# First ids read from the input into registers, tile 1 mixed into other banks, and a new order on VectorE for the first two pairs

### Which function is being tuned?

```python
y = jnp.einsum('bct,bcd->bdt', x, weights[condition])   # x (64, 64, 1024), 16 matrices of 64 x 64
z = jnp.einsum('bsd,od->bso', y, W) + b                 # W 1024 x 1024
u = jnp.einsum('bsd,edr->ebsr', y, A)                   # 8 experts, rank 16
m = jnp.einsum('ebsr,ero,e->bso', u, B, p_scores)
gamma = jnp.minimum(0.5 * norm(z) / (norm(m) + 1e-6), 1.0)   # norms along the last axis
out = x + z + gamma * m
```

### Which lines change?

The first four ids are read from the input into registers, two on SyncE's and two on ScalarE's sequencer; SyncE loads x of tile 0 first, and the issues of W11 are shared by both. `mixer` is cleared by VectorE. There are 8 warm-up matmuls in place of 12. Tile 1 is mixed into the banks `m_ps`, and no longer waits for the reading of `mix_ps`. For pairs 0 and 1 the first residuals (whole tiles), s1 and s4 go from GpSimd to VectorE, as does the bias difference, and the lists of VectorE and ScalarE are put into another order, with the halves of T1 to T4 handled one by one. The repeated step is as before. The helpers `make_t1` to `make_t4` and `split_t` lose their loop over the halves g; `mix` and `split_y` take the bank as an argument.

```diff
-    WARM = 12
+    WARM = 8
...
+        def mixed_1(h):
+            return m_ps[:, h * H:(h + 1) * H].rearrange("p (k n) -> p k n", k=HC)
+
+
+        def first_condition(engine, t, q):
+            n = t * PER + q
+            return engine.value_load(condition.rearrange("(o n) -> o n", o=1)[:, n:n + 1], min_val=0, max_val=E - 1)
+
+        def first_mixer(t, q):
+            return mixer[q * C:(q + 1) * C, t, q * C:(q + 1) * C]
+
+        def cond_block(e):
+            return cond_w[:, bass.ds(e, 1), :].rearrange("c e d -> c (e d)")
...
-            for r in range(2):
-                sp.dma_start(x_in[:, r, :], x_tiles[r]).then_inc(x_loaded[r], 16)
-            load_w(W11)
+            sp.dma_start(x_in[:, 0, :], x_tiles[0]).then_inc(x_loaded[0], 16)
+            sp.wait_ge(mixer_zeroed, 1)
+            sp.dma_start(first_mixer(0, 0), cond_block(first_condition(sp, 0, 0))).then_inc(mixer_loaded[0], 16)
+            sp.dma_start(x_in[:, 1, :], x_tiles[1]).then_inc(x_loaded[1], 16)
+            sp.dma_start(first_mixer(1, 0), cond_block(first_condition(sp, 1, 0))).then_inc(mixer_loaded[1], 16)
+            load_w(W11, (2, 3))
             load_w(W12)
+            sp.dma_start(cond_ids[:, :], condition.rearrange("(o n) -> o n", o=1)).then_inc(ids_loaded, 16)
             load_w(W21)
             sp.dma_start(a_raw, a.rearrange("(k p) e r -> p k (e r)", p=P)).then_inc(a_loaded, 16)
             load_w(W22)
-            sp.dma_start(bias[:, 0:2, :], b.rearrange("(o h n) -> o h n", o=1, h=2).to_broadcast([P, 2, H])
-                         ).then_inc(bias_loaded, 16)
             sp.dma_start(p_col, p_scores.rearrange("(e o) -> e o", o=1).unsqueeze(1)
                          .to_broadcast([X, R, 1])).then_inc(p_loaded, 16)
             sp.dma_start(b_raw, bm.rearrange("e r o -> (e r) o")).then_inc(bm_loaded, 16)
+            sp.dma_start(bias[:, 0:2, :], b.rearrange("(o h n) -> o h n", o=1, h=2).to_broadcast([P, 2, H])
+                         ).then_inc(bias_loaded, 16)
             for r in range(2):
...
-            nc.gpsimd.memset(mixer[:, :, :], 0.0).then_inc(mixer_zeroed, 1)
+            nc.gpsimd.memset(squares[:, :], 0.0).then_inc(idle_set, 1)
             nc.gpsimd.memset(half, 0.5).then_inc(half_set, 1)
-            nc.gpsimd.memset(squares[:, :], 0.0).then_inc(idle_set, 1)
             pool.wait_ge(half_set, 1)
-            pool.wait_ge(bias_loaded, 16)
-            nc.gpsimd.tensor_tensor(bias[:, 2, :], bias[:, 0, :], bias[:, 1, :], ALU.subtract
-                                    ).then_inc(bias_difference_ready, 1)
 
             def step(i, first, last):
                 for j in range(2):
                     p = 2 * i + j
                     opening = first and j == 0
-                    if not opening:
+                    if first and j == 1:
+                        norm_z1(0)
+                        norm_m(0, 1)
+                        norm_z0(0)
+                    elif not opening:
                         norm_z1(p - 1)
                         residual1(p - 1, 2 * (1 - j) + 1)
                         norm_m(p - 1, 1)
...
                         norm_z0(p - 1)
                         residual0(p - 1, 1 - j, 1)
                         make_s4(p)
-                    residual0(p, j, 0)
                     if not opening:
+                        residual0(p, j, 0)
                         norm_m(p - 1, 0)
 
             steps(pool, step)
...
-            act.dma_start(cond_ids[:, :], condition.rearrange("(o n) -> o n", o=1)).then_inc(ids_loaded, 16)
+            act.wait_ge(mixer_zeroed, 1)
+            act.dma_start(first_mixer(0, 1), cond_block(first_condition(act, 0, 1))).then_inc(mixer_loaded[0], 16)
+            for k in range(2):
+                act.dma_start(raw11[:, k, :], w_blocks[W11][k]).then_inc(w_loaded[W11][k], 16)
+            act.dma_start(first_mixer(1, 1), cond_block(first_condition(act, 1, 1))).then_inc(mixer_loaded[1], 16)
             act.wait_ge(half_set, 1)
             nc.scalar.activation(table_out, half, ACT.Square).then_inc(table_loaded, 1)
-            act.wait_ge(ids_loaded, 16)
-            act.wait_ge(mixer_zeroed, 1)
-            for r in range(2):
-                load_mixer(r, r)
+            split_y(0, 0, 0)
+            split_w(W11, (0,))
+            split_y(0, 0, 1)
+            split_w(W11, (1, 2, 3))
             for h in range(2):
-                split_y(0, 0, h)
-            split_w(W11)
-            for h in range(2):
-                split_y(1, 1, h)
+                split_y(1, 1, h, mixed_1)
             split_w(W12)
             split_w(W21)
             act.wait_ge(a_loaded, 16)
             nc.scalar.copy(a_hi[:, :, :], a_raw).then_inc(a_hi_ready, 1)
             split_w(W22)
+            act.wait_ge(bm_scaled, 1)
+            nc.scalar.copy(b_hi[:, :], b_raw).then_inc(b_hi_ready, 1)
             square_z11(0, 0, True)
             split_u(0, True)
-            split_t(T4)
-            act.wait_ge(bm_scaled, 1)
-            nc.scalar.copy(b_hi[:, :], b_raw).then_inc(b_hi_ready, 1)
             for h in range(2):
                 split_y(2, 0, h)
                 copy_y(1, h, True)
-            split_t(T2)
+            split_t(T4, 0)
+            split_t(T4, 1)
+            split_t(T2, 0)
             for h in range(2):
                 split_y(3, 1, h)
+            split_t(T2, 1)
             square_z1(0, True)
-            split_t(T1)
             square_m1(0, True)
-            split_t(T3)
+            square_z12(0, 0, m_squared[1])
+            split_s(1, S2, True)
+            split_t(T1, 0)
+            split_t(T1, 1)
+            split_s(1, S3, True)
+            split_t(T3, 0)
+            split_t(T3, 1)
+            split_s(1, S1, True)
...
                     opening, closing = first and j == 0, last and j == 1
                     if opening:
                         continue
-                    split_s(p, S2, first)
-                    square_z12(p - 1, 1 - j, m_squared[1])
-                    for n in (S3, S1, S4):
-                        split_s(p, n, first)
+                    if not first:
+                        split_s(p, S2)
+                        square_z12(p - 1, 1 - j, m_squared[1])
+                        for n in (S3, S1, S4):
+                            split_s(p, n)
                     square_z11(p, j, False)
+                    if first:
+                        split_s(p, S4, True)
...
+            nc.vector.memset(mixer[:, :, :], 0.0).then_inc(mixer_zeroed, 1)
+            split_y(0, 0, 0, True)
+            split_w(W11, (0,))
+            split_y(0, 0, 1, True)
+            split_w(W11, (1, 2, 3))
             for h in range(2):
-                split_y(0, 0, h, True)
-            split_w(W11)
-            for h in range(2):
-                split_y(0, 1, h, True)
+                split_y(0, 1, h, True, mixed_1)
             split_w(W12)
             split_w(W21)
             dve.wait_ge(a_hi_ready, 1)
             nc.vector.tensor_tensor(a_lo[:, :, :], a_raw, a_hi[:, :, :].bitcast(fp32), ALU.subtract).then_inc(a_lo_ready, 1)
             split_w(W22)
-            make_t3()
+            dve.wait_ge(bm_loaded, 16)
+            dve.wait_ge(p_loaded, 16)
+            nc.vector.tensor_scalar(b_raw, b_raw, p_col, None, ALU.mult).then_inc(bm_scaled, 1)
+            make_t3(0)
+            make_t3(1)
             dve.wait_ge(bias_loaded, 16)
             dve.wait_ge(plain_done, 5)
             nc.vector.tensor_tensor(z0[:, 0, lo], b_ps[:, :], bias[:, 0, :], ALU.add).then_inc(z11_ready, 1)
-            make_t1()
+            dve.wait_ge(b_hi_ready, 1)
+            nc.vector.tensor_tensor(b_lo[:, :], b_raw, b_hi[:, :].bitcast(fp32), ALU.subtract).then_inc(b_lo_ready, 1)
+            make_t1(0)
+            make_t1(1)
             dve.wait_ge(plain_done, 6)
             nc.vector.tensor_tensor(z1[:, lo], a_ps[:, :], bias[:, 0, :], ALU.add).then_inc(z21_ready, 1)
-            make_t2()
-            make_t4()
-            dve.wait_ge(bm_loaded, 16)
-            dve.wait_ge(p_loaded, 16)
-            nc.vector.tensor_scalar(b_raw, b_raw, p_col, None, ALU.mult).then_inc(bm_scaled, 1)
+            make_t2(0)
+            make_t2(1)
             split_u(0)
             dve.wait_ge(plain_done, 7)
             nc.vector.tensor_tensor(z0[:, 0, up_], c_ps[:, :], bias[:, 1, :], ALU.add).then_inc(z12_ready, 1)
-            split_t(T4)
-            dve.wait_ge(b_hi_ready, 1)
-            nc.vector.tensor_tensor(b_lo[:, :], b_raw, b_hi[:, :].bitcast(fp32), ALU.subtract).then_inc(b_lo_ready, 1)
-            split_y(1, 0, 0)
+            make_t4(0)
+            for h in range(2):
+                split_y(1, 0, h)
+            make_t4(1)
             dve.wait_ge(plain_done, 8)
             nc.vector.tensor_tensor(z1[:, up_], m_ps[:, lo], bias[:, 1, :], ALU.add).then_inc(z22_ready, 1)
-            split_y(1, 0, 1)
-            split_t(T2)
+            split_t(T4, 0)
+            split_t(T4, 1)
             split_y(1, 1, 0)
```

(123 more changed lines are left out.)

### What does the profiler show before the change?

The page is one execution under the profiler, slowest core; times in us unless marked ns, Lnnn a source line. Parts: engine busy times, 40 slices in busy tenths (PEclk is TensorE's granted clock), DMA queues, the critical chain, the costliest instruction groups (busy, mean ns, idle before and its releaser), DMA issues. The chain is left out here.

```text
span 943.2 us, 15151 instructions
## 1 busy us (share of the span) xinstructions
PE 917.3 (97%) x4888; PEld 790.1 (84%) x4888; DVE 571.8 (61%) x889; ACT 355.5 (38%) x694; POOL 338.9 (36%) x326
## 2 busy tenths in 40 slices
PE   7979999999999999999999999999999999999995
PEld 5768888888888888888888888888888888888884
DVE  3976555656555656555656555656555656555653
ACT  4443433433432433432433432433432433432431
POOL 1353323443323443323443323443323443323442
PEclk9989999999999999999999999999999999999998
DMA  9022112222112222112222112222112222112201
GB/s 328 13 71 92 45 72 92 92 69 91 45 69 92 92 69 91 46 69 92 92 69 91 46 69 92 92 69 91 46 69 92 92 69 91 46 69 92 93 23 67
DMA packets 32455, 75.16 MB, mean 80 GB/s; under 512 B 12729, under 2 KB 13754, under 8 KB 32442
## 3 DMA queue, kind: packets, MB, share of 16 engines
q1 hardware_dynamic: 32120, 74.93, 22.3%
q10 hardware_dynamic: 322, 0.07, 0.0%
HBM read 41.42 MB, written 33.55 MB: 79 GB/s over the span
## 5 line engine op out<-in xcount | busy, mean ns | idle before, releaser
L410 ACT CAST y_hi<-mix_ps 128x512 fp32r<-128x512 f32 x128 | 75.5, 591 | 320.9 <-PE mix_ps L776 320.9
L340 POOL TENSOR_TENSOR stats<-stats 128x1 f32<-128x1 f32 x32 | 17.7, 554 | 455.6 <-ACT squares L457 455.6
L617 DVE TENSOR_TENSOR s_lo<-s,s_hi 128x512 fp32r<-128x512 f32 x124 | 134.3, 1103 | 4.2
L776 PEld LDWEIGHTS mix_ps<-mixer,x_in 128*128 128x128 f32 x1024 | 125.6, 193 | 12.4 <-issue 6.9
L776 PE MATMUL mix_ps<-mixer,x_in 128*128 128x128 f32 x1024 | 126.7, 277 | 6.0 <-DMA mixer<-in_L_cond_weights_dram 3.4
L326 POOL TENSOR_TENSOR z<-z,x_in 128x512 f32<-128x512 f32 x64 | 82.8, 1294 | 118.6 <-ACT squares L438 118.6
L596 DVE TENSOR_TENSOR y_lo<-mix_ps,y_hi 128x512 fp32r<-128x512 f32 x128 | 87.9, 687 | 55.4 <-ACT s L416 41.2
L423 ACT CAST s_hi<-s 128x512 fp32r<-128x512 f32 x124 | 76.6, 618 | 114.2 <-POOL s L314 97.9
L789 PE MATMUL b_ps<-w_hi,y_hi 128*128 128x512 f32 x256 | 101.1, 395 | 6.4 <-DVE z L682 6.4
L789 PE MATMUL b_ps<-w_lo,y_hi 128*128 128x512 f32 x256 | 100.7, 393 | 0.0
L789 PE MATMUL b_ps<-w_hi,y_lo 128*128 128x512 f32 x256 | 100.3, 392 | 0.0
(11 more groups left out here) (110 smaller groups left out, 1846.1 us busy)
## 6 DMA issues: line engine op xcount, KB each, us to landing
x_in<-in_x_dram SPq DMA_DIRECT2D x64, 512.0 KB, 3.7
out_dram<-z SPq DMA_DIRECT2D x64, 512.0 KB, 2.7
w_hi_raw<-in_L_ffn_W_dram SPq DMA_DIRECT2D x8, 256.0 KB, 6.8
w_lo_raw<-in_L_ffn_W_dram SPq DMA_DIRECT2D x8, 256.0 KB, 7.3
mixer<-in_L_cond_weights_dram SPq DMA_DIRECT2D x124, 16.0 KB, 2.1
a_lo_raw<-in_L_ffn_A_dram SPq DMA_DIRECT2D x1, 512.0 KB, 8.5
bias<-in_L_ffn_b_dram SPq DMA_DIRECT2D x1, 512.0 KB, 8.2
b_lo_raw<-in_L_ffn_B_dram SPq DMA_DIRECT2D x1, 512.0 KB, 8.1
```

The source lines that it names most:

```text
L340: nc.gpsimd.tensor_tensor(stat(NORM_Z, 1), stat(Z_SQ, 1), half, ALU.pow).then_inc(norm_z_ready[1], 1)
L410: nc.scalar.copy(y_part(y_hi, r, h), mixed(h)).then_inc(y_hi_ready, 1)
L617: nc.vector.tensor_tensor(s_lo[:, n, :, :], s_raw(n), s_hi[:, n, :, :].bitcast(fp32), ALU.subtract).then_inc(s_lo_ready, 1)
L776: made = nc.tensor.matmul(mix_ps[:, h, k * P:(k + 1) * P], x_in[:, slot, (h * HC + k) * P:(h * HC + k + 1) * P], mixer[:, r, :], start=Tru ...
```

### How long did it take before?

| | |
|---|---|
| time, median of 3 (lowest to highest) | 945.18 us (944.28 to 945.48) |
| profiled execution, its own time | 945.04 us |
| its span | 943.2 us |
| mean granted TensorE clock | 0.991 |
| TensorE busy | 917.3 us, 97% |
| VectorE busy | 571.8 us, 61% |
| ScalarE busy | 355.5 us, 38% |
| GpSimd busy | 338.9 us, 36% |

### Did it help?

The edit hardly moved the run time (-0.21%).

| | before | changed |
|---|---|---|
| time, median of 12 each (lowest to highest) | 945.64 us (944.28 to 947.74) | 944.62 us (941.65 to 945.44) |
| ratio of the two | | 0.9979, 95% interval 0.9969 to 0.9989 |
| profiled execution: time, span | 945.04 us, 943.2 us | 944.63 us, 942.8 us |
| mean granted TensorE clock | 0.991 | 0.989 |

The changed kernel is faster by 0.2%: 1.0 us between the medians, 2.0 us by the ratio. In the two profiled executions the spans differ by 0.4 us.

A forecast was written before the change was run, and what follows sets the result against it. The prediction took TensorE to bound the kernel, busy 97% of the span, with only the first 75 us open to change. Its sum was 945.2 - 4 (start) - 1 (middle) = 940.2 us, range 936.3 to 943.4.

The forecast's parts named there:

- The start: First stall: ids read into registers bring the first large product to about 12.5 us instead of 16.6, worth 4 us.
- the other side: At the start, slow id reads delay W11, no gain; pair 2's mixing waits 9 us: 946 us; chance of slower 0.04.
- The middle: Second stall: TensorE's 6.42 us wait for VectorE goes, another before pair 2's mixing comes; of some 8 us, 1 credited.

### Why was the prediction wrong?

**The main cause.** The change moved by 0.2% because each of its halves made a new wait of the size of the one that it removed. At the start, tile 1's mixer blocks hold TensorE until 13.7 us, by the reading of their ids and by the weights and x requested ahead of them, and the first large product starts at 16.93 us in place of 16.60. With the old start put back and only the new order kept, the kernel took 944.63 us, the same as the change's 944.62. In the middle, TensorE's wait of 6.4 us for a bias addition is replaced by one of 8.1 us for x and blocks, whose request waits for the first tile's residual, late in VectorE's list; with this one addition moved up by ten operations the kernel took 936.81 us. With that, and with a fixed block for tile 1 in place of the two reads of its ids (a kernel that leaves out the choice of those blocks), it took 933.36.

**What bounds the kernel.** The prediction said that TensorE does, and that only the first 75 us can change. Right: the lead at 81 us, 0.45 us, is that of the whole span, 0.4 us.

**The start, credited with 4 us. This step failed.** Tile 0's mixing was forecast at 6.5 to 7.5 us and came at 6.35. The next step put the first large product at 12.5 us; it came at 16.93, 0.3 us later than before. The prediction said that tile 1's blocks and x are requested later, but put the reads of tile 1's ids, which stand ahead of those requests, into its sum at next to nothing; an expensive read appears only as its way to the other side. Measured, these reads took 3.0 us of SyncE's sequencer and 3.4 us of ScalarE's. With a fixed block for tile 1 and no read of its ids, the product started at 13.82 us and the kernel took 941.89 us (2.7 us less by the medians, 1.3 us by the ratios to before). The other part is the queue: those blocks, issued by 6.5 us behind x and two chunks of W, were there at 12.0, and when they were issued ahead of x and the chunks as well, TensorE didn't wait for them and the product started at 11.91. The clock also fell while TensorE was idle, and tile 1's mixing took 3.5 us at 1.2 GHz in place of 2.0. So the first product could come 5.0 us earlier (3.1 us by the reads, 1.9 by the order of requests), the size of what was forecast, but in kernels that leave out the choice of blocks; none of it was in the change as written. With the reads kept and only the two blocks ahead of x and the chunks, the kernel took 942.24 us.

The Trainium skill, "DMA: Bandwidth & Descriptors", section "Latency and other measured facts", gives a `tensor_load` a floor of about 600 ns. The same section of the Trainium skill says that an access to the device's memory takes 0.2 us on average and 2 us at high load. The direction agrees, if the reads of ids here are such loads: 2.0 us stood between the issues where no transfer had been requested since the first blocks, 3.0 and 3.4 where x or weights just had. No read here came near the floor: none took less than 2.0 us of its sequencer. The measurement decides. No run shows what the start would gain with reads of 600 ns; without tile 1's reads the product started 2.8 us earlier than before the change, and not 4.

**The middle, credited with 1 us.** The mechanism was right: x and the blocks for pair 2 can be requested only after the first tile's residual, and TensorE waits there with a loss of clock. The date was right in part by luck, since two errors cancel. The prediction put the residual at about 64 us and allowed 6 us from it to the mixing, for requests and landing; the residual ran from 64.46 to 65.67, later than that, and the mixing followed after 4.4 us, at 70.07 (forecast: 70 to 71). The credit was a judgement, not a sum, and came close: between the first large product and pair 1's up-projection, just behind the mixing of pair 2, 0.8 us was won.

**The other side.** It was said to come true if reads took several us each, W11 waited behind them and the start gained nothing: 946 us. The reads did take that long and the start gained nothing, but what held the first product was tile 1's blocks, not W11. The time was 944.62, since the new wait in the middle was 8.1 us and not 9, and the middle still won a little. The range ended at 943.4, and the chance of a gain over 0.2% was put at 0.87: too high, since no row of before could price a read from the device's memory, and the forecast took a cheap one.

### What carries over to other kernels?

A read of a value from the device's memory into a register held its whole sequencer here, issues behind it included, for 2.0 to 3.4 us: price it by a measured one, and put small blocks that the first products need ahead of the bulk loads. Where a wait is removed on the path, follow each request for the next data back to the operation that frees its buffer, and ask where that operation stands in its engine's list: an operation whose result nobody on the path reads can still be the one that sets the time. When two stalls in series are cured on paper, forecast each by its own next mark (first large product, next mixing), so that one failed step shows.

### What did the runs show of the hardware?

- A sequencer stood 2.0 to 2.1 us for an id read into a register when no transfer had been requested since the two 16 KB blocks just before, 2.9 us (1.1 to 4.0 us) behind one request for 512 KB of x, and 3.0 to 3.4 us just after requests for x or 256 KB chunks of W.
- A mixing that waited for blocks of 16 KB began 1.7 us after their issue with the queues nearly empty, and 3.9, 5.0, 5.1 and 5.5 us after it behind x and chunks of W (four traces).
- The granted clock fell from 1.00 to 0.50 while TensorE was idle (1.00 in the window 62 to 64 us, 0.63 in 64 to 66, idle since 62), and products ran at 0.50 up to 74 us; a mixing of 16 matmuls took 3.75 us there and 1.95 us otherwise. Without that wait the clock stayed at 1.00.
- Tile 0's mixing took 3.7 us in four executions with the new start or a variant of it and 2.0 us in two, each time at a recorded clock of 1.00. The runs don't show why.
